# A Macaron block with a state-space mixer: far tiles on sixteen small tiles, states before own tiles, nineteen Toeplitz places, last down products block by block

## The diff under test

The far tiles are taken four banks at a time. The rows of group quarter `q` are turned by 32·q, in the parameters on the host and in the tables, so that successive products lie on sixteen tiles of 32 by 32 that differ in rows and columns. All states come before the own tiles 2 to 7, and each own tile has a bank of its own. The Toeplitz blocks get eight more places: in the output weights (read again later), in the squares' buffer, in the scan's result and in the values' buffer. The scan takes all groups at once, ScalarE does half of the spreading after it, and VectorE takes over the copies to tokens. The last down products wait block by block, and bias and residual are added ahead of them.

```diff
-TRING = 11
+WO_SLOT, SQ_SLOT, RBD_SLOT, VK_SLOT = 11, 12, 13, 15
+SLOTS = list(range(15)) + list(range(8)) + list(range(15, 19)) + [8, 9, 10, 11, 0]
...
+        toep += [wo.rearrange("p l j n -> p (l j) n"), block_of(sqf.rearrange("p a b -> p (a b)"))]
+        toep += [block_of(flat_rbd[:, i * GC * P:(i + 1) * GC * P]) for i in range(2)]
+        toep += [block_of(vk[:, i * GC * P:(i + 1) * GC * P]) for i in range(4)]
...
+        def last_downs(pe, m, us):
+            cg = LCHUNKS * (m + 1) - 1
+            for u in us:
+                f = HB_ORDER[u]
+                w = HB[f][1]
+                pe.wait_ge(s_hid, FB * cg + u + 1)
+                last = pe.matmul(TK[:, :], w2[0:w, DEPTH - 1, f, :], hid[0:w, f, :], start=(u == 0), stop=(u == FB - 1))
+            if FB - 1 in us:
+                last.then_inc(s_down, 1)
...
+        def prepare_last(dve):
+            q = CHUNKS - 1
+            link(dve, dve.tensor_scalar(xcols(xa, q), xcols(xb, q), par[:, DEPTH - 1, 2:3], 0.5, ALU.add, ALU.mult))
+            dve.tensor_tensor(main(q), main(q), xcols(xa, q), ALU.add).then_inc(s_fin, 1)
+
+        def finish_last(dve, m):
+            cg = LCHUNKS * (m + 1) - 1
+            dve.wait_ge(s_down, cg + 1)
+            dve.wait_ge(s_fin, cg + 1)
+            dve.scalar_tensor_tensor(out=main(CHUNKS - 1), in0=TK[:, :], scalar=0.5, in1=main(CHUNKS - 1),
+                                     op0=ALU.mult, op1=ALU.add).then_inc(s_mac, 1)
...
-                pe.wait_ge(s_hid, FB * (cg + 1) + FB)
-                down_blocks(pe, last_l)
+                last_downs(pe, m, range(FB))
...
-        OWN = [bank[i] for i in (2, 3, 4, 5, 6, 7)]
+        OWN = [bank[i] for i in (2, 3, 6, 7, 4, 5, 0, 1)]
...
-            def far_tiles(q):
-                pe.wait_ge(s_r, q // 4 + 1)
+            def far_tiles(half):
+                pe.wait_ge(s_r, half + 1)
+                pe.wait_ge(s_ra, half + 1)
                 for j in range(4):
-                    g = 4 * q + j
                     for c in range(2):
-                        for u in range(GC // 2):
-                            h = slice(32 * u, 32 * (u + 1))
-                            last = pe.matmul(OWN[q % len(OWN)][h, j * P:(j + 1) * P],
-                                             rbd[h, c, g, :, :].rearrange("p h t -> p (h t)"),
-                                             powers(c, g)[h, :], start=False, stop=(c == 1), skip_group_check=True)
-                last.then_inc(s_yg, 1)
+                        for q in range(4 * half, 4 * half + 4):
+                            for u in range(GC // 2):
+                                g = 4 * q + j
+                                h = slice(32 * ((u + q) % 4), 32 * ((u + q) % 4) + 32)
+                                last = pe.matmul(OWN[q][32 * u:32 * (u + 1), j * P:(j + 1) * P],
+                                                 rbd[h, c, g, :, :].rearrange("p h t -> p (h t)"),
+                                                 powers(c, g)[h, :], start=False, stop=(c == 1), skip_group_check=True)
+                                if j == 3 and c == 1 and u == GC // 2 - 1:
+                                    last.then_inc(s_yg, 1)
...
             for n in range(VUNITS):
                 if n + 2 < VUNITS:
                     v_transposes(n + 2)
                 states(n)
-                if n < 4:
-                    project_in(*PE_ORDER[12 + n])
-                elif n in (8, 12):
-                    pe.wait_ge(s_silu, 4 * CHUNKS)
-                    own_tile(n // 4)
+            project_in(*PE_ORDER[12])
+            project_in(*PE_ORDER[13])
             pe.wait_ge(s_ve, VUNITS)
+            own_tile(2)
+            project_in(*PE_ORDER[14])
+            project_in(*PE_ORDER[15])
+            own_tile(3)
+            pe.wait_ge(s_silu, 4 * CHUNKS)
             own_tile(4)
             own_tile(5)
             pe.wait_ge(s_ur, GR // GC)
-            for q in range(GR // 4):
-                far_tiles(q)
-                if 1 <= q < 3:
-                    own_tile(q + 5)
-                if q:
-                    to_tokens(q - 1)
-            to_tokens(GR // 4 - 1)
+            own_tile(6)
+            far_tiles(0)
+            own_tile(7)
+            to_tokens(0)
+            to_tokens(1)
+            far_tiles(1)
+            for q in range(2, GR // 4):
+                to_tokens(q)
...
+            act.wait_ge(s_tg, RBD_SLOT + 2)
+            act.wait_ge(s_scan, 1)
+            for hf in range(2):
+                gs = slice(hf * GR // 2, (hf + 1) * GR // 2)
+                act.activation(rbd[:, :, gs, 1, :], sh[:, :, gs, :], ACT.Copy, scale=pair[:, 1:2]).then_inc(s_ra, 1)
             for q in range(GR // 4):
                 act.wait_ge(s_yg, q + 1)
-                act.activation(tmp[:, q % 2, :], OWN[q % len(OWN)][:, :], ACT.Copy).then_inc(s_ye, 1)
-                if q:
-                    to_tokens(q - 1)
-            to_tokens(GR // 4 - 1)
+                if q > 1:
+                    act.wait_ge(s_yk, q - 1)
+                act.activation(tmp[:, q % 2, :], OWN[q][:, :], ACT.Copy).then_inc(s_ye, 1)
...
-            for hf in range(2):
-                own_states(2 * hf)
-                own_states(2 * hf + 1)
-                scan(hf)
+            for b in range(GR // GC):
+                own_states(b)
+            scan()
+
+            dve.wait_ge(s_tg, SLOTS.index(VK_SLOT) + 4)
+            for q in range(GR // 4):
+                dve.wait_ge(s_yk, q + 1)
+                dve.tensor_copy(ysb[:, 4 * q * GC:4 * (q + 1) * GC, :].rearrange("p h t -> p (h t)"),
+                                OWN[q][:, :]).then_inc(s_yl, 1)
...
             for l in range(DEPTH):
+                sp.dma_start(wo[:, l], ins["wo"][l].rearrange("(j p) n -> p j n", p=P)).then_inc(s_wo_in[l], 16)
                 sp.dma_start(wqkv[:, l, :], ins["wqkv"][l]).then_inc(s_wa[l], 16)
...
+def turned_rows():
+    p = np.arange(P)[:, None]
+    return (p - 32 * np.arange(4)[None, :]) % P
```

More of the change, by code:

```diff
@@ L155, in build @@
         x_tok = take(DIN // 2, 4, TILES)
+        block_of = lambda ap: ap.rearrange("p (a b) -> p a b", a=GC)
         xs = vk.rearrange("p (a b c) -> p a b c", a=2, b=TILES)
@@ L172, in build @@
         tv = take(NTV)
-        blockd = take(GC)
+        blockd = take(4, GC)
         pair = take(2)
@@ L182, in build @@
         xc = [early[:, i * CHUNK:(i + 1) * CHUNK] for i in range(2)]
+        flat_rbd = rbd.rearrange("p a b c d -> p (a b c d)")
+        toep += [wo.rearrange("p l j n -> p (l j) n"), block_of(sqf.rearrange("p a b -> p (a b)"))]
+        toep += [block_of(flat_rbd[:, i * GC * P:(i + 1) * GC * P]) for i in range(2)]
+        toep += [block_of(vk[:, i * GC * P:(i + 1) * GC * P]) for i in range(4)]
         early = sh.rearrange("p a b c -> p (a b c)")
@@ L304, in build @@
         s_kd = sem("s_kd")
-        s_toep = [sem(f"s_toep{i}") for i in range(TRING)]
+        s_toep = [sem(f"s_toep{i}") for i in range(VK_SLOT + 4)]
         s_ipk = sem("s_ipk")
@@ L314, in build @@
         s_ur = sem("s_ur")
+        s_scan = sem("s_scan")
         s_r = sem("s_r")
+        s_ra = sem("s_ra")
         s_tg = sem("s_tg")
@@ L454, in finish_chunk, with link @@
                                          op0=ALU.mult, op1=ALU.add).then_inc(s_mac, 1)
+        linked = [0]
+        def link(dve, ins):
+            linked[0] += 1
+            ins.then_inc(s_link, 1)
+            dve.wait_ge(s_link, linked[0])
+        def prepare_last(dve):
[8 more added lines that the diff above has]
+                                     op0=ALU.mult, op1=ALU.add).then_inc(s_mac, 1)
         def macaron_pe(pe, m):
@@ L586, in out_project @@
                 t, l = t0 + i, i // TILES
-                if m == 0 and i % TILES == 0:
-                    pe.wait_ge(s_wo_in[l], 16)
+                if i % TILES == 0:
+                    pe.wait_ge(s_wo_in[l], 16 * (m + 1))
                 pe.wait_ge(s_eo, t + 1)
@@ L1032, in macaron_dve @@
                 norm_vare(dve, MIX_N[2], TQ)
+                prepare_last(dve)
                 norm_scale(dve, MIX_N[2], TQ, xcols(xa, 2))
@@ L1037, in macaron_dve @@
                 norm_scale(dve, n, QB, y)
+            if m:
+                prepare_last(dve)
             for u in range(FB):
@@ L1040, in macaron_dve @@
             if m:
-                finish_chunk(dve, cg + 1)
+                finish_last(dve, m)
         def macaron_pool(pool, m):
@@ L1189, in power_step @@
             last.then_inc(s_pw, 1)
[L1191 to L1197, removed]
         def spread_powers(dve, c):
@@ L1279, in coefficients @@
                     dve.tensor_scalar(kab[:, 1, c, :], s_(5), -1.0, None, ALU.mult)
-                    last = tt(cb[:, c, :, :], bc(blockd.unsqueeze(1), (P, GR, GC)),
-                              bc(s_((6, 10)[c]).unsqueeze(2), (P, GR, GC)), ALU.mult)
+                    for a in range(2):
+                        at = slice(a * GR // 2, (a + 1) * GR // 2)
```

(95 more changed lines are left out.)

## The program it belongs to

```python
x = x + 0.5 * ffn(layernorm(x))        # 2 layers: local attention + gated MLP
x = x + mixer(layernorm(x))
x = x + 0.5 * ffn(layernorm(x))        # the same weights again

def mixer(hidden):
    x, z = split(einsum('bld,ed->bel', hidden, in_proj_w))       # 2 x 256 channels
    x = silu(causal_depthwise_conv4(x) + conv_b)
    K = 2 * real(einsum('hn,hnl->hl', C * dB, exp(dtA * l)))     # 16 complex states a channel
    x = causal_conv(x, K) + D_skip * x                           # length 1024
    return einsum('bel,de->bld', x * silu(z), out_proj_w)
```

## Where the time went without the edit

| | |
|---|---|
| time, median of 3 | 878.53 us |
| time of the profiled execution / its span | 877.15 us / 875.2 us |
| TensorE busy over the span | 93% |
| VectorE, ScalarE, GpSimd busy | 71%, 67%, 57% |
| 424.2 to 459.8 us: TensorE busy, granted clock, DMA share | 28.45 of 35.6 us, 0.98, 0.93 |
| 459.8 to 490.0 us: TensorE busy, granted clock, DMA share | 28.94 of 30.2 us, 0.91, 0.36 |
| Toeplitz loads | 32 of 512 KB, the first issued at 383.6 us, the last at 464.6 us |

### One profiled run, no edit

How to read it: one execution, slowest core, us unless ns; L and a number is a source line. 1 busy time by engine, 2 the same in 40 slices (tenths; PEclk the granted TensorE clock), 3 DMA queues, 4 the chain that set the end, 5 groups by cost and what they waited for, 6 DMA issues and landing times. The chain is left out here.

```text
span 875.2 us, 23294 instructions
## 1 busy us (share of the span) xinstructions
PE 818.2 (93%) x9010; PEld 554.1 (63%) x9010; DVE 618.1 (71%) x1230; ACT 587.4 (67%) x1749; POOL 501.3 (57%) x239
## 2 busy tenths in 40 slices
PE   6799999999999999988979988999999999999987
PEld 5476656666666666644558656766766666666663
DVE  3899878888899997537172367786767767686733
ACT  1468888787878888524522228877878787878761
POOL 4988858676676766020000059885868576776700
PEclk9999999999999999999998999999999999999999
DMA  6233311112121201055684412111211112111201
GB/s 208 67 81 98 134 37 39 42 33 50 25 52 23 50 23 40 7 135 143 156 236 120 170 37 49 38 44 32 50 32 43 37 38 50 25 39 25 50 21 41
DMA packets 55841, 57.32 MB, mean 65 GB/s; under 512 B 5386, under 2 KB 40628, under 8 KB 55348
## 3 DMA queue, kind: packets, MB, share of 16 engines
q1 hardware_dynamic: 55732, 55.84, 24.4%
HBM read 27.25 MB, written 3.41 MB: 35 GB/s over the span
## 5 line engine op out<-in xcount | busy, mean ns | idle before, releaser
L1057 POOL TENSOR_TENSOR rn<-smax,exp_half 128x16 f32<-128x16 f32 x64 | 187.6, 2932 | 21.4 <-DVE smax L934 19.6
L814 ACT ACTIVATE arena<-bank,mx 128x128 f32<-128x128 f32 x512 | 181.1, 406 | 1.2 <-DVE mx L904 1.2
L1067 POOL TENSOR_TENSOR arena<-arena,rn 128x1024 f32<-128x1024 f32 x64 | 121.9, 1905 | 99.0 <-DVE arena L916 96.5
L1050 POOL TENSOR_TENSOR arena<-arena 128x1024 f32<-128x1024 f32 x64 | 151.2, 2362 | 45.6 <-DVE arena L895 45.5
L379 POOL TENSOR_TENSOR rstd<-vare,exp_half 128x4 f32<-128x4 f32 x28 | 29.5, 1054 | 192.1 <-DVE vare L373 192.1
L814 ACT ACTIVATION_READ_ACCUMULATOR arena<-bank,mx 128x1 f32 x512 | 126.2, 246 | 0.0
L795 ACT ACTIVATE vk<-bank 128x512 f32<-128x512 f32 x64 | 38.2, 597 | 87.5 <-PE bank L491 87.5
L893 DVE TENSOR_TENSOR arena<-bank,arena 128x512 f32<-128x512 f32 x128 | 87.4, 683 | 11.9 <-PE bank L480 11.5
L904 DVE TENSOR_REDUCE mx<-bank 128x4 f32<-128x512 f32 x128 | 82.3, 685 | 17.8 <-PE bank L536 16.8
L423 PE MATMUL bank<-arena,w 128*128 128x512 f32 (+1 forms) x192 | 87.7, 602 | 2.0 <-DVE xa L390 0.9
L916 DVE TENSOR_TENSOR arena<-arena,rsum 128x512 f32<-128x512 f32 x128 | 82.8, 689 | 2.2
(11 more groups left out here) (173 smaller groups left out, 1524.9 us busy)
## 6 DMA issues: line engine op xcount, KB each, us to landing
vk<-vk SPq DMA_DIRECT2D x128, 128.0 KB, 2.3
arena<-kpad SPq DMA_DIRECT2D x32, 512.0 KB, 7.2
arena<-xa SPq DMA_DIRECT2D x32, 128.0 KB, 2.3
arena<-xb SPq DMA_DIRECT2D x32, 128.0 KB, 2.3
arena<-in_wqkv SPq DMA_DIRECT2D x4, 768.0 KB, 5.0
rotd<-arena SPq DMA_DIRECT2D x1, 2048.0 KB, 7.1
arena<-rotd SPq DMA_DIRECT2D x2, 1024.0 KB, 9.2
x_main<-in_x SPq DMA_DIRECT2D x4, 256.0 KB, 3.9
```

The costliest lines, as they stand in the source:

```text
L814: last = act.activation(prob[:, r, j, :], SC[r][:, j * P:(j + 1) * P], ACT.Exp, bias=mx[:, 4 * r + j:4 * r + j + 1], accum_out=esum[:, t % ...
L1050: pool.tensor_tensor(t1[t % 2], t1[t % 2], t2[t % 2], ALU.add).then_inc(s_add, 1)
L1057: pool.tensor_tensor(rn[:, :], smax[:, t % 2, :], exp_half[:, :], ALU.pow).then_inc(s_rn, 1)
L1067: pool.tensor_tensor(qkn[t % 2].rearrange("p (h d) -> p h d", d=DH), t1[t % 2].rearrange("p (h d) -> p h d", d=DH), bc(rn[:, :].unsqueeze( ...
```

## On the chip

New time over old: 0.9904, so faster.

The changed kernel takes 870.27 us (median of 11 runs, 865.68 to 873.35) against 878.53 us (11 runs of the kernel before, 874.77 to 882.73). The ratio is 0.9904, 95% interval 0.9881 to 0.9926: 8.3 us faster, where 18.6 us were forecast. The profiled execution took 873.35 us, with a span of 871.6 us; it is the slowest of the eleven, so its trace is read by stages and not by its end. In a stretch near its start (22 to 44 us) the granted clock was 0.84 where the kernel before had 1.00; nothing of the change acts there. All runs compared here are in the fast state.

A forecast was written before the change was run, and what follows sets the result against it. TensorE was taken to bound the kernel from 424.2 to 490.1 us (states, own tiles, far tiles). Savings 7 + 2.2 + 8.6 - 2 + 2.3 + 0.5 = 18.6 us take 878.5 to 860 us, 80% range 853 to 869.

The forecast's parts named there:

- TensorE stands still 7.3 us for Toeplitz blocks; about 7 us go: Before own tiles and states: waits put down to late Toeplitz blocks; more places and states first remove about 7 us.
- Without the longest wait 2.2 us of slow records go: Own tiles: 86 records after the longest wait took 57 ns each against 31 ns; some 2.2 us goes with it.
- The far tiles' records cost 14.4 ns each on sixteen tiles, 8.6 us less: Far tiles: with sixteen tiles in use record issue limits, 512 records take 7.4 us instead of 16.0 us.
- the 16.0 us of the forecast: Far tiles before the change: 128 records at 3.99 us, taken as 16.0 us for all 512.
- If the small tiles stay four abreast, 868.5 us: Far tiles: fallback case without the gain from sixteen tiles, whole kernel 868.5 us; no chance of its own given.
- 9.2 us of waits and slow clock: States and own tiles: the forecast savings of 7 us of waits and 2.2 us of slow records together.
- Exposed copies give 2 us back: Behind the far tiles: copies before and after the last token transposes become exposed, costing about 2 us.
- The longer scan should fit beside TensorE's work: Scan of all groups at once: expected to be hidden beside TensorE's work, no cost in the sum.
- The end, 2.3 us: Kernel end: two of three down products move into and before a 1.56 us wait, one closing pass goes; 2.3 us.
- The same in the first half, 0.5 us: First half: the same change to down products and closing pass as at the very end saves 0.5 us.
- Tiles that share columns exclude each other, 908 us: Far tiles: 512 records run singly at some 107 ns, 55 us for 16, total about 908 us; slower given 0.03.

## Afterwards

### Why the prediction was right about the direction and wrong about the size

The kernel became 8.3 us faster (878.53 to 870.27 us); 18.6 us were forecast, with a range of 853 to 869 us. Two profiled executions of the changed kernel, of 873.35 and 866.45 us, show where the gain comes from: the far tiles, 3.3 and 3.5 us, the end of the kernel, 2.4 us in both, the end of the first half, 0.55 us in both, and, in the second only, 2.4 us fewer stalls in the states and own tiles. The main cause of the missing part is the supply of TensorE's instructions. They come in blocks of 128 records (two records make one float32 product); in this stage one block followed another at 3.45 us at best, and later beside the Toeplitz loads. In the profiles of the kernel before and of these two executions, every stall of over 0.2 us without a named releaser in this stage stands on this count of 128 and ends 2.3 to 2.8 us after a packet of the instruction queue starts. When the last 17 Toeplitz loads were left out, all such stalls ahead of the far tiles vanished, the stage from first own tile to first output transpose fell from 58.8 or 63.0 us to 51.0 us, and the kernel took 863.76 us.

- **"TensorE stands still 7.3 us for Toeplitz blocks; about 7 us go."** This is the step that failed first. The cause was wrong: the waits had no releaser in the profile, and three of them stood in the middle of a states unit and the longest 42 records into own tiles, where the program has no wait. A version of the kernel before that never waits for a late block took 877.48 us against 878.41 us and kept its 3.5 us stall at the same record. After the change these stalls are 7.2 us in one profile and 4.9 us in another.
- **"Without the longest wait 2.2 us of slow records go."** The stalls stayed, and slow stretches behind them. Before, the granted clock was 0.50 for 4.9 us (459.8 to 464.7 us), behind a stall of 3.5 us; after, 0.70 from 439.6 to 445.2 us and 0.61 from 450.6 to 455.0 us in the first profile, some 1 us more lost than before, and 0.52 for 3.2 us in the second, some 0.8 us less. Only without the loads was it 1.00 throughout.
- **"The far tiles' records cost 14.4 ns each on sixteen tiles, 8.6 us less."** The size of a record was right, 14.4 to 14.8 ns, and the busy time of the far tiles fell from 15.7 to 7.9 us. But 4.0 to 4.2 us of stalls came in, so that the far tiles went from 15.2 to 11.9 and 11.7 us: 3.3 to 3.5 us of 8.6 arrived. A further 0.8 us was never there, since the 16.0 us of the forecast scaled up 128 records that began at a slow clock. At 31 ns a record, 128 records took 3.9 us and their instructions were always there; at 14.5 ns they take 1.9 us and wait for a supply of 3.45 us. With half the records left out the far tiles took 6.7 us less, 26 ns a record, which is the supply's price and not the records'.
- **"If the small tiles stay four abreast, 868.5 us."** The changed kernel with its far tiles in four-abreast order took 871.63 us, not distinguishable from the changed kernel's 870.28 us. In its trace the far tiles took 13.8 us, so only some 2 us of the far tiles' gain came with the sixteen tiles at once; the 868.5 us rested on the same wrong 9.2 us of waits and slow clock.
- **"Exposed copies give 2 us back."** Oversized. From the last far tile to the first output transpose it is 4.8 us instead of 2.1 us, of which four groups of token transposes (0.59 us each, 2.4 us) only moved there; some 0.4 us is new.
- **"The longer scan should fit beside TensorE's work."** Right: TensorE has no wait for it in this stage, in either profile.
- **"The end, 2.3 us."** Right: 2.4 us. **"The same in the first half, 0.5 us."** Right: 0.55 us.
- **"Tiles that share columns exclude each other, 908 us."** Did not happen: the records became twice as fast.

Put together for the two profiles: stage -2.9 or -7.0 us, end -2.4 us, first half -0.55 us, that is -5.9 or -10.0 us, with the measured -8.3 us between them. Inside the stage about 1 us and 0.7 us are not accounted for by far tiles, stalls, clock and copies. Why an instruction packet starts as late as it does, with quiet DMA engines or beside loads, is open.

The Trainium skill, page "Runtime: NRT & Kernel Launch", section "Instruction fetch mechanics", says that the sequencer streams instructions in blocks of 16 KiB, 256 instructions, and that crossing a block is mostly hidden. The traces agree with the block (16.4 KB a packet, stalls only at multiples of 128 records, each with its weight load). They agree with "mostly hidden" in the Macaron halves, where TensorE's waits without a releaser come to 2.5 us in all (0.8 us from 40 to 380 us and 1.7 us from 505 to 870 us of the kernel after). In this stage they do not: stalls of up to 2.6 us a block remain once 128 records are done in less than 3.45 us or a load stands in line. The measurement decides. Counting the records between the stalls of the kernel before would have told this ahead of time.

### What to carry to other kernels

An idle stretch whose releaser is "issue" and which stands inside a run of instructions without a wait is not a late buffer; count the records between such stretches, and look when the packets of the instruction queue move, before buying more buffers. A run of many tiny products is bound by the instructions that it takes, here 27 ns a record of quiet supply. Making each record shorter than that brings only what the blocks already at hand allow (from 23.6 to 14.5 ns a record the far tiles got 2 us shorter, where the records alone shrank by 4.7 us), while fewer records bring the full price. Heavy loads beside such a stretch delay the supply, and a slow TensorE clock followed the longest stalls, so that they cost a second time.

### What the runs showed of the hardware that was not expected

- Instructions of TensorE came in packets of 16.4 KB, one for 128 float32 records with their weight loads. Where TensorE stood for them, it went on 2.3 to 2.8 us after the packet's start (3.2 us once, in the run with half the far tiles, behind a packet that took 2.1 us). Back to back their blocks were 3.45 us apart in both profiles of the changed kernel where no load ran (3.7 us in the run with light loads), and 5.1 to 7.5 us with Toeplitz loads at some 290 GB/s. In both kernels a packet of this stage took 0.9 to 1.3 us of one DMA engine either way; it was its start that came late.
- Smaller loads were no kinder: 17 loads of 128 packets instead of 1,024 moved a sixth of the bytes in 14 us, at 100 instead of 30 ns of an engine a packet, and one block of instructions came so late that TensorE stood 9.16 us.
- Some lead can be built up: without the loads the far tiles did 233 records before their first stall, against 105 with them.
- On 32 by 32 tiles a record of 128 columns took 29.4 ns in the kernel before (64 records a piece at full clock, one diagonal of four tiles), 23.6 ns in the four-abreast order of the changed kernel (256 in a row, each bank on a diagonal turned against the last; which of the two made the difference was not separated), and 14.5 ns with all sixteen tiles interleaved. The Trainium skill, page "TensorEngine Tiling (Array Packing)", section "Theoretical Speedup", gives up to 16 times as the most for both dimensions; here the step from 4 to 16 tiles gave 2.0 times in the record (29.4 to 14.5 ns) and 1.3 times in the stage's far tiles (15.2 to 11.8 us).
